# Layer-1 splat attention of a four-layer tower: two images per tile, block-diagonal, with the weights multiplied first

### Which function is being tuned?

```python
def _L1_attn_ref(token_embeddings, splat_positions, splat_log_scales, splat_amplitudes, Wv, Wo):
    x, p = token_embeddings, splat_positions            # x: images x 37 x 256, p: 64 x 256
    x2 = jnp.sum(x * x, axis=-1, keepdims=True)
    p2 = jnp.sum(p * p, axis=-1)
    xp = jnp.einsum('btd,sd->bts', x, p)
    d2 = jnp.maximum(x2 + p2[None, None, :] - 2.0 * xp, 0.0)
    scales = jnp.exp(splat_log_scales)
    gauss = splat_amplitudes * jnp.exp(-0.5 * d2 / (scales * scales))
    attn = jnp.einsum('bis,bjs->bij', gauss, gauss)
    attn = attn / (jnp.sum(attn, axis=-1, keepdims=True) + EPS)
    v = jnp.einsum('btd,de->bte', x, Wv)
    out = jnp.einsum('bij,bjd->bid', attn, v)
    return jnp.einsum('btd,de->bte', out, Wo)
```

### What does the change do?

Two images share a tile: their gauss weights stand on partitions 0 to 63 and 64 to 127, block-diagonal with zeros beside, so that one matmul serves both. Wv and Wo are multiplied once (in block 1's time) and the values are x Wv Wo. A column of ones beside the values makes the denominators one more column of moments and outputs. The outputs come out with tokens on partitions, are scaled there, turned back by two transposes a pair and added to the residual. The weights are loaded at the head of block 1, the parameters prepared in it; evacuations are shared between ScalarE and VectorE; GpSimd zeroes the padding. Buffer offsets and semaphore counts follow and are left out, and so are long removed parts, which stand in the kernel above.

```diff
         def block1_sync():
             sp = nc.sync
             sp.dma_start(gate_w[:, :], inp["gates"]).then_inc(gate_loaded, 16)
+            splat_loads()
             sp.wait_ge(router_dve, ROUTE["experts"])
...
             pe.matmul(PS[:, 6, 0:8], const("ones"), sums1[:, :, NTL - 1], start=True, stop=True).then_inc(router_pe, 1)
+            splat_weights_pe()
             pe.wait_ge(router_dve, ROUTE["indices"])
 
             def turn_x(b):
...
             a.activation(e1, e1, ACT.Exp).then_inc(router_act, 1)
+            splat_weights_act()
 
             def silu(b):
...
 
+            splat_parameters_dve()
+
             def evacuate_x(b):
...
+        def splat_loads():
+            sp = nc.sync
+            sp.wait_ge(h_ready, NG)
+            sp.dma_start(wA[:, 0:w2.at - D - 2], inp["splat"]).then_inc(wA_loaded, 16)
+            for i in range(2):
+                sp.dma_start(sp_p[half2(i), :], inp["splat_side"]).then_inc(wA_loaded, 16)
+
+        def half2(i):
+
+            return slice(i * S2, (i + 1) * S2)
+
+        def splat_weights_pe():
+            pe = nc.tensor
+            pe.wait_ge(wA_loaded, 64)
+            for c in range(KD):
+                for k in range(KD):
+                    mm = pe.matmul(PS[:, 7, c * D:(c + 1) * D], sp_wvT[:, k, c * P:(c + 1) * P], sp_wo[:, k, :],
+                                   start=(k == 0), stop=(k == 1))
+            mm.then_inc(sp_d_ready, 1)
+            pe.wait_ge(sp_v_evac_act, 2)
+
+        def splat_weights_act():
+            a = nc.scalar
+            a.wait_ge(wA_loaded, 64)
+            a.activation(sp_col[:, 0:1], sp_p[:, D:D + 1], ACT.Exp).then_inc(sp_v_evac_act, 1)
+            a.wait_ge(sp_d_ready, 1)
+            a.activation(sp_w.rearrange("q k n -> q (k n)"), PS[:, 7, :], ACT.Copy).then_inc(sp_v_evac_act, 1)
+
+        def splat_parameters_dve():
+            v = nc.vector
+            v.wait_ge(wA_loaded, 64)
+            v.tensor_scalar(sp_pm2, sp_pT, -2.0, None, ALU.mult)
+            dve_then(v.tensor_tensor(sp_tmp, sp_p[:, 0:D], sp_p[:, 0:D], ALU.mult))
+            v.tensor_reduce(sp_col[:, 1:2], sp_tmp, AX, ALU.add)
+            v.wait_ge(sp_v_evac_act, 1)
+            dve_then(v.tensor_tensor(sp_col[:, 2:3], sp_col[:, 0:1], sp_col[:, 0:1], ALU.mult))
+            dve_then(v.reciprocal(sp_col[:, 4:5], sp_col[:, 2:3]))
+            v.tensor_scalar(sp_col[:, 3:4], sp_col[:, 4:5], -0.5, None, ALU.mult).then_inc(sp_d2_ready, 1)
+
+        def block2_pool():
+            po = nc.gpsimd
+            block_before(po, 2)
+            po.memset(sp_v[:, :, D:D + 1], 1.0)
+            po.memset(sp_g.rearrange("q p i t -> q (p i t)"), 0.0).then_inc(sp_zeroed, 1)
 
         def block2_pe():
             pe = nc.tensor
             block_before(pe, 2)
...
+            pe.wait_ge(sp_d2_ready, 1)
+            for c in range(2):
                 for k in range(KD):
-                    pe.matmul(PS[0:S2, g, 0:GN], sp_pm2[:, k, :], hgroup(k, g), start=(k == 0), stop=False)
+                    for i in range(2):
+                        pe.matmul(PS[half2(i), c, 0:HC * T], sp_pm2[:, k, :],
+                                  hP[:, k, c * NP + i:(c + 1) * NP:2, 0:T], start=(k == 0), stop=False,
+                                  skip_group_check=True)
+                pe.wait_ge(sp_sq_ready, 2 * c + 2)
                 for k in range(KD):
-                    mm = pe.matmul(PS[0:S2, g, 0:GN], const("ones")[:, 0:S2], sp_sq[:, k, g * GN:(g + 1) * GN],
-                                   start=False, stop=(k == 1))
+                    for i in range(2):
+                        sq = sp_sq[:, k, :].rearrange("q (p i t) -> q p i t", i=2, t=T)
+                        mm = pe.matmul(PS[half2(i), c, 0:HC * T], const("ones")[:, 0:S2],
+                                       sq[:, c * HC:(c + 1) * HC, i, :], start=False, stop=(k == 1),
+                                       skip_group_check=True)
                 mm.then_inc(sp_d_ready, 1)
...
             for p in range(NP):
                 if p >= 4:
-                    pe.wait_ge(sp_v_evac, p - 3)
+                    if p % 2:
+                        pe.wait_ge(sp_v_evac_dve, p // 2 - 1)
+                    else:
+                        pe.wait_ge(sp_v_evac_act, 2 + p // 2 - 1)
                 for k in range(KD):
-                    mm = pe.matmul(PS[:, 4 + p % 4, 0:D], hpair(k, p), sp_wv[:, k, :], start=(k == 0), stop=(k == 1))
+                    mm = pe.matmul(PS[:, 4 + p % 4, 0:D], hpair(k, p), sp_w[:, k, :], start=(k == 0), stop=(k == 1))
                 mm.then_inc(sp_v_ready, 1)
...
+            for p in range(NP):
+                if p % HC == 0:
+                    pe.wait_ge(sp_g_ready, 2 * (p // HC) + 2)
+                mm = pe.transpose(PS[:, p // 4, (p % 4) * P:(p % 4 + 1) * P],
+                                  sp_g[:, p].rearrange("q i t -> q (i t)"), ident)
+                if p % 4 == 3:
+                    mm.then_inc(sp_t_ready, 1)
 
             def moments(p):
...
+                pe.wait_ge(sp_gt_ready, p // 4 + 1)
+                if p < 2:
+                    pe.wait_ge(sp_v_evac_act, 2 + HC)
+                    pe.wait_ge(sp_v_evac_dve, HC)
+                else:
+                    pe.wait_ge(sp_m_evac, p - 1)
+                pe.matmul(PS[:, 4 + p % 2, 0:D + 1], sp_gt[:, p, :], sp_v[:, p, :], start=True,
+                          stop=True).then_inc(sp_m_ready, 1)
 
             def outputs(p):
                 pe.wait_ge(sp_m_evac, p + 1)
-                pe.wait_ge(sp_c_ready, p + 2)
                 if p >= 2:
                     pe.wait_ge(sp_out_ready, p - 1)
...
+                pe.matmul(PS[:, 6 + p % 2, 0:D + 1], sp_g[:, p].rearrange("q i t -> q (i t)"), sp_m[:, p % 2, :],
+                          start=True, stop=True).then_inc(sp_u_ready, 1)
+
+            def turn_outputs(p):
+                pe.wait_ge(sp_out_ready, p + 1)
+                pe.wait_ge(sp_gt_ready, 4)
+                if p >= 4:
+                    pe.wait_ge(res_ready, RES_END[0] + p - 3)
+                for k in range(KD):
+                    mm = pe.transpose(PS[:, p % 4, k * P:(k + 1) * P], sp_on[:, p % 2, k * P:(k + 1) * P], ident)
+                mm.then_inc(sp_turned, 1)
+
+            moments(0)
+            moments(1)
             for p in range(NP):
-                moments(p)
-                if p + 1 < NP:
-                    turn(p + 1)
+                outputs(p)
+                if p + 2 < NP:
+                    moments(p + 2)
                 if p:
-                    outputs(p - 1)
-            outputs(NP - 1)
-            project_pe(sp_wo, lambda e: e.wait_ge(sp_out_ready, NP))
+                    turn_outputs(p - 1)
+            turn_outputs(NP - 1)
             ln_pe(2)
...
+            def values(p):
+                a.wait_ge(sp_v_ready, p + 1)
+                a.activation(sp_v[:, p, 0:D], PS[:, 4 + p % 4, 0:D], ACT.Copy).then_inc(sp_v_evac_act, 1)
+
+            def exponent(c):
+                a.wait_ge(sp_d2_ready, 1 + c + 1)
+                sl = slice(c * HC * T, (c + 1) * HC * T)
+                a.activation(sp_raw[:, sl], sp_raw[:, sl], ACT.Exp, scale=sp_col[:, 3:4]).then_inc(sp_exp_ready, 1)
+
+            exponent(0)
+            values(0)
+            exponent(1)
+            for p in range(2, NP, 2):
+                values(p)
+            for x in range(4):
+                a.wait_ge(sp_t_ready, x + 1)
+                a.activation(sp_gt[:, 4 * x:4 * x + 4, :].rearrange("q p n -> q (p n)"), PS[:, x, :],
+                             ACT.Copy).then_inc(sp_gt_ready, 1)
+
+            def moments(p):
                 a.wait_ge(sp_m_ready, p + 1)
                 if p >= 2:
                     a.wait_ge(sp_u_ready, p - 1)
-                a.activation(sp_m[0:S2, p % 2], PS[0:S2, 2:4, 0:D], ACT.Copy).then_inc(sp_m_evac, 1)
+                a.activation(sp_m[:, p % 2, :], PS[:, 4 + p % 2, 0:D + 1], ACT.Copy).then_inc(sp_m_evac, 1)
+
+            def outputs(p):
+                a.wait_ge(sp_rec_ready, p + 1)
+                if p >= 2:
+                    a.wait_ge(sp_turned, p - 1)
+                a.activation(sp_on[:, p % 2, :], PS[:, 6 + p % 2, 0:D], ACT.Identity, bias=zcol[:, 0:1],
+                             scale=sp_rec[:, p:p + 1]).then_inc(sp_out_ready, 1)
+
+            moments(0)
+            moments(1)
+            for p in range(NP):
+                if p + 2 < NP:
+                    moments(p + 2)
+                outputs(p)
             ln_act(2)
 
...
+            def distances(c):
+                v.wait_ge(sp_d_ready, 1 + c + 1)
+                v.tensor_scalar(sp_raw[:, c * HC * T:(c + 1) * HC * T], PS[:, c, 0:HC * T], sp_col[:, 1:2], 0.0, ALU.add,
                                 ALU.max).then_inc(sp_d2_ready, 1)
+
+            def gauss(c):
+                v.wait_ge(sp_exp_ready, c + 1)
+                v.wait_ge(sp_zeroed, 1)
+                for i in range(2):
```

(113 more changed lines are left out.)

4 lines of the change are left out of this document (removed).

### Where does the old version spend its time?

One profiled execution on the slowest core, in us unless ns is written; L12 is line 12 of the kernel. 1 busy time (PEld: TensorE's weight loads), 2 busy tenths in 40 slices (PEclk: granted clock), 3 DMA queues, 4 the chain that ended last, 5 costly groups with the idle time before them and its releaser, 6 DMA issues.

```text
span 1763.7 us, 28206 instructions
## 1 busy us (share of the span) xinstructions
PE 1389.4 (79%) x11354; PEld 1051.3 (60%) x11354; DVE 860.7 (49%) x1512; ACT 427.6 (24%) x762; POOL 303.4 (17%) x636
## 2 busy tenths in 40 slices
PE   7984599739988999988787878779989996209980
PEld 6763599617766777755565656546767764205540
DVE  3773122254336666633555555524387977622113
ACT  1432011121121111163424232241233333002121
POOL 2002200130000000042455556401000000041004
PEclk9996799957579999988777788879989999559995
DMA  5003688610002222200000000001200002418971
GB/s 218 2 2 124 233 305 314 213 41 1 1 0 70 70 89 91 92 36 1 1 1 1 1 1 2 1 0 52 79 3 2 3 2 81 161 47 324 420 286 45
DMA packets 39995, 150.64 MB, mean 85 GB/s; under 512 B 5399, under 2 KB 18160, under 8 KB 31434
## 3 DMA queue, kind: packets, MB, share of 16 engines
q1 hardware_dynamic: 36170, 142.70, 21.9%
q0 software_dynamic: 3712, 6.34, 1.1%
HBM read 137.33 MB, written 15.05 MB: 86 GB/s over the span
## 4 chain that ended last, share of the span: by engine, by line
PE 64%; DVE 14%; issue 8%; POOL 6%; ACT 3%; DMA 3%; SPq 1%; POOLq 0%; DVEq 0%; ACTq 0%
PE PS L894 10%; PE PS L1188 5%; PE PS L877 5%; PE PS L1200 3%; PE PS L2569 2%; PE PS L1819 2%; DVE arena L686 2%; PE PS L215 2%; PE PS L1465 2%; PE PS L1792 1%; PE PS L306 1%; PE PS L504 1%; PE PS L1874 1%; PE PS L1893 1%; PE PS L1742 1%
## 5 line engine op out<-in xcount | busy, mean ns | idle before, releaser
L894 PE MATMUL PS<-hP,ring 128*128 128x296 f32 x768 | 211.9, 419 | 9.2 <-DVE hP L242 5.6
L894 PEld LDWEIGHTS PS<-hP,ring 128*128 128x128 f32 x768 | 147.3, 192 | 58.2 <-DVE hP L242 6.1
L877 PE MATMUL PS<-arena,ring 128*128 128x296 f32 x384 | 111.6, 413 | 2.6 <-DVE arena L945 2.6
L920 ACT ACTIVATE arena<-PS 128x296 f32<-128x296 f32 x96 | 40.0, 417 | 251.5 <-PE PS L894 251.5
L945 DVE TENSOR_TENSOR arena<-arena,PS 128x296 f32<-128x296 f32 x96 | 44.3, 463 | 106.5 <-ACT arena L920 106.2
L877 PEld LDWEIGHTS PS<-arena,ring 128*128 128x128 f32 x384 | 72.1, 189 | 27.4 <-DVE arena L945 2.4
L1819 PE MATMUL PS<-acc,arena 121*64 121x127 f32 x512 | 54.6, 400 | 42.8 <-issue 39.3
L2691 POOL DMA_INDIRECT rows<-arena x20 | 19.4, 971 | 362.4 <-DVE arena L2824 356.6
L1819 PEld LDWEIGHTS PS<-acc,arena 121*64 121x64 f32 x512 | 49.2, 213 | 46.0 <-issue 46.0
L1188 PE MATMUL PS<-arena,ring 128*128 128x128 f32 x448 | 56.7, 282 | 0.6 <-DVE arena L1348 0.6
L528 PE MATMUL PS<-arena 128*37 128x296 f32 x384 | 56.9, 419 | 0.0
(11 more groups left out here) (437 smaller groups left out, 3005.9 us busy)
## 6 DMA issues: line engine op xcount, KB each, us to landing
ring<-in_ffn SPq DMA_DIRECT2D x14, 1536.0 KB, 8.6
arena<-scratch SPq DMA_DIRECT2D x16, 592.0 KB, 5.1
wA<-in_ffn SPq DMA_DIRECT2D x6, 1536.0 KB, 8.7
spare<-in_ffn SPq DMA_DIRECT2D x6, 1536.0 KB, 8.9
ring<-in_experts SPq DMA_DIRECT2D x8, 1024.0 KB, 8.4
wA<-in_experts SPq DMA_DIRECT2D x8, 1024.0 KB, 11.8
hP<-in_experts SPq DMA_DIRECT2D x16, 512.0 KB, 14.3
ring<-in_ffn SPq DMA_DIRECT2D x18, 384.0 KB, 3.0
```

Of the source, the lines that this page charges most:

```text
L877: mm = pe.matmul(PS[:, 4 + 2 * (g % 2) + c, 0:GN], ring[:, s, at:at + P], hact[:, x % 2, :], start=(u == 0), stop=(u == U - 1))
L894: mm = pe.matmul(PS[:, 2 * (x % 2) + b, 0:GN], ring[:, s, at:at + P], hgroup(k, g), start=(k == 0), stop=(k == KD - 1))
```

### How fast was the old version?

| | |
|---|---|
| time, median of 3 runs | 1761.69 us (1759.81 to 1766.1) |
| the profiled execution's own time | 1765.51 us, its span 1763.7 us |
| busy, share of the span | PE 79%, PEld 60%, DVE 49%, ACT 24%, POOL 17% |
| chain that ended last | PE 64%, DVE 14%, issue 8%, POOL 6%, ACT 3%, DMA 3% |
| mean granted TensorE clock | 0.854 |
| granted clock from 380 to 390 us | 0.50 |
| one VectorE sum or product of 128x296, operands in SBUF (L242) | 463 ns |
| one VectorE operation on 128x5 (L1285 to L1290) | 155 to 170 ns |

### What was expected?

TensorE's chain of waits was taken to bound the layer-1 attention. From 386.6: distances 10, values 14.0, transposes 1.9, backlog 1.4, loop 19.2, tail 1.7, to 435; LayerNorm 55 us earlier, no projection. Predicted 1709 us, range 1700 to 1725.

### Did it help?

Run time went down by 3.4%.

The changed kernel takes 1703.78 us, median of 4 runs (1700.55 to 1705.99), against 1762.43 us for the kernel before in the same comparison. The ratio is 0.9664, with a 95% interval of 0.9638 to 0.9690: 55 to 64 us less.

The account below looks back on a forecast made before the run.

Parts of the forecast that it names:

- the loop: Layer-1 attention's pair loop: 63.5 us at clock 0.50 becomes 16 x 1.2 = 19.2 us.
- the projection: End of layer-1 attention: its 10.8 us go, since the product of weights is made in block 1.
- the 1723 us forecast for a loop at half clock: Pair loop: if TensorE's clock falls all the same, the loop takes 35 us and the gain is 39.
- the argument on the clock: Pair loop: the new matmuls fill all 128 rows, like the values at 1.00; the clock was called the doubt.
- the distances: Layer-1 attention, ahead of the values: 10 us, same work, the first ones no longer behind the squares.
- A pair of the loop takes 1.1 us at full clock, say 1.2: Pair loop: two 257-column matmuls at 0.44 us and two transposes at 0.12; ScalarE and VectorE fit under 1.1, narrowly.
- Transposes and evacuation backlog 3.3, loop 19.2, tail 1.7: Behind the values: grouped transposes 1.9 us, ScalarE's backlog 1.4, loop 19.2, last reciprocal, scaling, turn and sum 1.7.
- The weight product is hidden in block 1: Block 1, behind the router's VectorE work and row scatter; slower case: its waits delay the expert stage, 1767 us, given little.
- The working's 55 us: LayerNorm behind the layer-1 attention: begins 55 us earlier, and nothing behind it gives that back.

### Why was the prediction right?

The prediction, 1709 us within 1700 to 1725, held: 1703.78 us. It held by the two terms that carry it, the loop and the projection. The range was wide enough to take in also the 1723 us forecast for a loop at half clock, so the total alone does not confirm the argument on the clock. The attention was forecast at 52.3 us and took 46.4, mostly because the distances were priced too high.

**The main cause.** The layer-1 attention, from the turning back of the tokens to the LayerNorm, fell from 107.4 to 46.4 us, and 42.8 of these 61.1 us are the loop over pairs of images. Of the rest 11.8 are the projection that is gone, 3.8 the distances, 2.6 shorter waits and starts. A pair took 3.86 us at a granted TensorE clock of 0.50 and takes 1.12 us at 1.00 (2.4 GHz). Two things multiply in it:

- The clock. The old output matmuls had 64 of 128 rows and 37 moving columns (the columns of the operand that streams past the loaded weights), and the clock stayed at 0.50 for the whole loop although TensorE counted as busy in 61.5 of its 63.4 us. With the same matmuls padded to 128 rows and 128 moving columns the clock rose to 1.00 in the loop, a pair went from 4.20 to 2.31 us, and the kernel fell to 1741.87 us (ratio to the kernel before 0.9867, 0.9840 to 0.9893); padded to 128 rows alone or to 128 columns alone it stayed at 0.50 and gained nothing (1767.95 and 1763.79 us, ratios to the kernel before of 1.0023 and 1.0005). The clock thus accounts for something between 25 us (16 x (3.86 - 2.31)) and 31 us (half of 16 x 3.86, an estimate: no run kept the 37-column loop at 1.00, but with the wait ahead of it shortened, four of its output records ran before the clock fell and took 0.42 us, where they take 0.81 to 0.85 at 0.50). The Trainium skill, "TensorE: Matmul & The Clock Gate", Part 1, says that the gate goes by how busy the PE has been recently; the trace agrees only in part, since the profile's busy share was near 100% at 0.50.
- The shape of the work. A pair had 17 records: twelve for the outputs, each with a weight load of 128 columns for 37 moving ones, four for the moments and one transpose. Now it has six, four of them with 257 moving columns, and the turn of the weights stands ahead of the loop. In the padded old loop at full clock the outputs' twelve records took 1.53 of 2.31 us; the two that replace them take 0.43 of 1.12. This is the remaining 12 to 18 us. The short matmuls had not been paying for their columns: at 0.50, 128 of them in place of 37 raised a pair only from 3.86 to 4.01 us. No run swaps the operands back alone, so how this part divides between the swap, the denominators as one more column and the two images at once is not shown, but for the bounds below.

**What was not the cause.** The wait of 3.3 us ahead of the old loop: with it shortened the old loop stayed at 0.50 and 3.86 us a pair, and the kernel took 1757.02 us. A wait of 2.7 us put into the changed kernel lowered its clock for some 3.5 us only. Nor was it, as the change's outward form suggests, the block-diagonal matmul for two images: with moments and outputs made image by image, from 64 rows to 64 output partitions, but with the same 257 moving columns, the loop kept the clock at 1.00, a pair took 1.39 us and the attention 3.5 us more (the kernel 1705.11 us). The matmuls of the two images ran side by side: the four records of the moments took 0.43 us, as two full ones do, those of the outputs 0.58. The Trainium skill, "TensorEngine Tiling (Array Packing)", Key Properties, says that different tiles can load weights and multiply in parallel; the trace agrees with this number. So the block-diagonal form by itself gives about 4 us. That the two images stand on different rows and output partitions is worth more: with the loop's matmuls issued twice, one behind the other, a pair took 1.95 us, so form and placing together are worth up to 13 us (16 x 0.83).

Point by point:

- *A pair of the loop takes 1.1 us at full clock, say 1.2.* Right: 1.12. TensorE bounds it: with its matmuls issued twice a pair took 1.95 us and the attention 12.0 us more. The 0.42 us for each of ScalarE's two evacuations was read from a copy of VectorE's; on ScalarE the plain one took 0.39 and the scaled one 0.56. VectorE's sum took 0.30 and not 0.46. Both were off the path, so neither error showed.
- *The clock stays up because the new matmuls fill all 128 rows; if it falls all the same, 1723 us.* The clock stayed at 1.00, but the reason was at most half right. In the old loop filled rows alone were not enough, only rows and columns together. And matmuls that fill only 64 rows and 64 output partitions, two side by side with 257 moving columns, kept the clock at 1.00 as well.
- *Distances 10 us, the same work as before.* This term was mis-sized: 6.2 us. The matmuls for the two images write to different halves of PSUM's partitions and ran side by side: eight records of 296 columns in 1.00 us, where four took 1.00 before.
- *Transposes and evacuation backlog 3.3, loop 19.2, tail 1.7: 24.2 us from the values' end to the LayerNorm.* It was 22.2 (405.07 to 427.31). The backlog overlapped the first matmuls of the loop.
- *The projection goes, 10.8 us and the sum behind it.* Right: 11.8 us. With the projection alone put back the attention took 9.6 us more (8.25 of it matmuls, at full clock), and the kernel 1710.40 us; the old matmuls took 10.77, since they began at the loop's low clock.
- *The weight product is hidden in block 1, and nothing behind the attention gives time back.* Right. Without the product the tokens were turned back at 382.75 us, with it at 380.96, and the span behind the LayerNorm's start was 1272.8 us against 1273.6. (The working's 55 us give 1707; the 1709 stated has 2 us more that no term explains.)

What stays open is why the clock stayed low under the old loop's matmuls, beyond what the padded loops show. The padded rows held zeros; whether the rows or the data in them matter was not tried, and other sizes than 64 and 128 rows, 37, 128 and 257 columns neither.

### What carries over to other kernels?

Read the granted clock beside the busy share: TensorE at 100% busy and 0.50 is a stage where the clock can be won. Matmuls with few rows and few moving columns (here 64 and 37) are the first suspect; make the long operand the moving one, and fill the rows, or use both halves of the array at once by giving two small matmuls different rows and different output partitions. Before crediting a packing trick, undo it alone: here the block-diagonal matmul was worth about 4 us of 59, and the two images at once, in whatever form, at most 13; the clock was worth about 25 or more.

### What did the runs show of the hardware that was not expected?

- A busy TensorE can stay at half clock: in the old loop without the wait ahead of it, 54 us from 416 to 470 at a busy share of 100% and a granted clock of 0.50, with output matmuls of 64 rows and 37 columns. Padding rows and columns, that is more work in each matmul, made the kernel about 22 us faster.
- With both paddings the clock fell at the loop's start and was back only some 14 us into the loop. Behind the wait of 2.7 us put into the changed kernel it was back about 3.5 us after it fell, under transposes and matmuls of 257 columns.
- Matmuls that write to different halves of the output partitions overlapped even when they stood two and two: 6.5 us for the distances, 6.2 us when alternating, 10.0 us when all wrote to the same half.
- A scaled evacuation of 256 columns from PSUM (with a scale and a bias for each partition) took 560 ns on ScalarE, a plain copy of 257 columns 391 ns.
